# Expert weights split into 2-byte halves inside the attention loop, in place, on ScalarE and GpSimd

## The chip, the cores and the metric
One Trainium2 chip; the program runs on 8 cores at once. The time is device microseconds of the slowest core. Profiles are of one execution, on its slowest core.

## What is computed
Two transformer layers on x of 2 x 1024 tokens with 128 features. Layer 0 has 16 heads of size 64 over 1024 tokens and a feed-forward part whose weights come quantised:

```python
x = _layernorm(x + _L0_attn_ref(x, ...), axis=-1)
x = _layernorm(x + _L0_ffn_ref(x, ...), axis=-1)
x = _layernorm(x + _L1_attn_ref(x, ...), axis=-1)
x = _layernorm(x + _L1_ffn_ref(x, ...), axis=-1)
```

The last part is a mixture of experts: a shared one and eight routed ones, all computed for every token and weighted by the gates of the two best.

```python
shared = jnp.maximum(normed @ sw1 + sb1, 0.0) @ sw2 + sb2
probs = jax.nn.sigmoid(flat @ router_w.T)
scores, idx = jax.lax.top_k(probs, TOPK)
h = jnp.maximum(jnp.einsum('td,edh->teh', flat, ew1) + eb1[None, :, :], 0.0)
eo = jnp.einsum('teh,eho->teo', h, ew2) + eb2[None, :, :]
routed = jnp.einsum('teo,te->to', eo, comb)
```

Each expert has a first weight of 128 x 512 and a second of 512 x 128, in 4-byte floats.

## The kernel before, in words
Four cores share a batch element; each does the whole of layer 0's attention and feed-forward for its element and then its own 256 tokens of layer 1. The order of work on each engine is written out by hand, with semaphores between the engines.

`attend_heads` is the long part, the attention loop. Its unit is `G` (256 of them, `ALL`): one head, one half of the queries (512) and one block of 128 keys. Eight units make a step, four steps a pair of heads. For each unit TensorE makes the scores (`scores`, L291 and L298), a product for the row maxima eleven units ahead (`max_scores`, L280, into two banks in turn), and the products with V five and six units behind (`times_v`, L319 and L321). ScalarE takes the exponential (L423). The probabilities are split in two 2-byte halves: the upper half is read in place, the low half is subtracted by GpSimd in units 0, 2, 3, 5 and 6 of a step (L580) and by VectorE in units 1, 4 and 7 (L520), each engine in order. VectorE reduces the maxima (`reduce`, L440): the maximum product of unit t waits until the reduce of t - 2 is done. At the end of a step it also negates them (L446), and SP sends that row into the query tile (`load_row`). GpSimd adds and scales the outputs of a step in unit 7 (`add_o`, L555 and L558). At places in `X_AT` come the projections of the next pair of heads (L240 to L242, taken by ScalarE L376 and VectorE L451), the turning of the outputs (L249, L380) and the product with wp (L256, L459). VectorE dequantises the feed-forward weights in units 98, 106, 114 and 122 (L481); GpSimd stages the weights of the next pair in unit 12 of 32 (`stage`).

`load_later` (L203) sends the loads that nobody needs soon from SP: 26 of them, spread evenly over 31 steps. They are eight small ones and then, for each of nine experts (`FFNS` = 9, the shared one first), the first and the second weight, 256 KB each. Three engines later wait for all of them (`later_counts`).

`rest_of_layers` has the stages after the loop. VectorE normalises (`leave`, L973; L1026), TensorE transposes (L747, L845). The experts' weights are split here. GpSimd goes over the nine second weights after its additions of the bias: scale by 64 in place (L715), cast to a 2-byte half (L717), subtract for the low half (L719). ScalarE and VectorE split the first weights of experts 1 to 8 into two halves that keep the 4-byte format fp32r (`split_w1`, L882 and L978), in a ring of three. Three of these come before the experts, the other five in their loop. The first weight of the shared expert is used whole (L849).

For each expert n from 1 on TensorE makes 12 first products of 256 columns (`first_product`, L824 to L826: four blocks, low by high, high by low, high by high), then the 24 second products of 128 columns of the expert before (`second_product`, L836 to L838). ScalarE applies the bias and the maximum with zero (L936), VectorE splits the result (`split_r`, L1074) and adds each expert's output with its gate (`take`, L1081 and L1085). The gates come from a sigmoid (L939) and a selection on VectorE; L1065 divides them by 64.

```python
for G in range(ALL + LAGS[1] + 1):
    if G < ALL:
        scores(G)
    if G + MAX_AHEAD < ALL:
        max_scores(G + MAX_AHEAD)
    if (use := x_at(G)) in x_use:
        use_x(use)
    for g, lag in enumerate(LAGS):
        if 0 <= G - lag < ALL:
            times_v(G - lag, g)
```

## Time and profile before

| | us |
|---|---|
| median of 3 runs | 417.36 (417.06 to 417.72) |
| span of the profiled execution, slowest core | 415.2 |
| spans of the eight cores | 412.8 to 415.2 |
| attention loop, first exponential to last product with V | 33 to 334 |
| feed-forward and layer 1's attention | 334 to 380 |
| experts and the end | 380 to 415 |

The profiled execution's own time outside its span is not listed; the median of the runs stands 2.2 us above the span. In the rows below PE is TensorE's matmul, PEld its weight load, DVE VectorE, ACT ScalarE, POOL GpSimd and SP SyncE. L followed by a number is a line of the kernel. Buffer numbers are left out of names, so the tiles of one family share a name.

### The profile page before, as it was taken

Reading aid. Unit: us, or ns where it says so; the run is one execution under the profiler, and the core shown is the slowest. Engines: PE = TensorE matmul, PEld = TensorE weight load, DVE = VectorE, ACT = ScalarE, POOL = GpSimd, SP = SyncE. Lnnn points to the kernel's source line nnn. Section 1 sums busy time; section 2 is a strip of 40 time slices with the busy share of each in tenths; the row PEclk is TensorE's granted clock in tenths of the full one; section 3 lists DMA queues with packets and bytes.
Section 4 is the critical chain, followed back from the end, with each engine's and each line's share of the span. In section 5 each row is a group of like instructions: output and inputs, shape, how many; then the busy total and the mean of one; then the engine's idle time right before and its main releaser. Section 6 shows DMA issues by size and latency. Waiting matters only on the chain.

```text
span 415.2 us, 12315 instructions; the slowest of 8 cores (412.8 to 415.2 us)
## 1 busy us (share of the span) xinstructions
PE 389.8 (94%) x3738; PEld 274.8 (66%) x3738; DVE 356.8 (86%) x674; ACT 257.5 (62%) x492; POOL 265.4 (64%) x293
## 2 busy tenths in 40 slices
PE   5988999999999999999999999999999988797895
PEld 5744665676667666756766676667667765667895
DVE  4789898899999999999899999988998766685886
ACT  2746665665675666566656766665666765664764
POOL 1335698687678768686877687676786614998000
PEclk9899999999999999999999999999999999999999
DMA  6640162133013401431331144105300000000000
GB/s 202 165 98 0 25 150 59 28 84 79 5 29 78 125 5 36 112 85 28 84 97 28 27 104 103 29 18 123 94 27 27 27 3 0 10 5 2 2 3 13
DMA packets 24063, 23.00 MB, mean 55 GB/s; under 512 B 6969, under 2 KB 15682, under 8 KB 24002
## 3 DMA queue, kind: packets, MB, share of 16 engines
q1 hardware_dynamic: 23426, 21.11, 20.7%
q10 hardware_dynamic: 576, 1.11, 1.0%
q8 instruction: 34, 0.56, 0.5%
q14 instruction: 27, 0.22, 0.2%
HBM read 9.34 MB, written 0.13 MB: 23 GB/s over the span
## 4 chain that ended last, share of the span: by engine, by line
PE 84%; DVE 6%; issue 4%; DMA 3%; ACT 2%; DVEq 0%; ACTq 0%; SPq 0%
PE bank_m L280 14%; PE bank_o L319 13%; PE bank_s L298 13%; PE bank_s L291 12%; PE bank_o L321 7%; PE bank_x L256 3%; DVE maxes L440 3%; PE bank_x L240 2%; PE bank_s L740 2%; PE bank_x L242 2%; PE bank_x L249 2%; PE bank_x L241 2%; PE bank_s L734 2%; DMA probs<-in_xt 1%; DMA qb<-negmax 1%
## 5 line engine op out<-in xcount | busy, mean ns | idle before, releaser
L423 ACT ACTIVATE probs<-bank_s 128x512 f32<-128x512 f32 x256 | 153.1, 598 | 89.3 <-PE bank_s L298 82.9
L580 POOL TENSOR_TENSOR probs_lo<-probs 128x512 f16<-128x512 f32 x157 | 168.9, 1087 | 57.0 <-ACT probs L423 56.7
L440 DVE TENSOR_REDUCE maxes<-bank_m 128x1 f32<-128x512 f32 x256 | 168.7, 681 | 13.2 <-PE bank_m L280 10.8
L319 PE MATMUL bank_o<-arena,probs 128*128 128x129 f16 x1024 | 122.5, 220 | 0.0
L321 PE MATMUL bank_o<-arena,probs_lo 128*128 128x65 f16 x1024 | 115.6, 192 | 0.0
L319 PEld LDWEIGHTS bank_o<-arena,probs 128*128 128x128 bf16 x1024 | 93.8, 98 | 25.7 <-issue 7.3
L321 PEld LDWEIGHTS bank_o<-arena,probs_lo 128*128 128x128 f16 x1024 | 91.4, 98 | 21.7
L280 PE MATMUL bank_m<-ka,qa 128*128 128x512 f16 x256 | 97.1, 380 | 4.8 <-DVE maxes L440 4.0
L298 PE MATMUL bank_s<-qb,kb 65*128 65x512 bf16 x256 | 97.6, 381 | 1.2 <-DMA qb<-negmax 1.2
L291 PE MATMUL bank_s<-qa,ka 128*128 128x512 f16 x256 | 96.9, 378 | 0.0
L520 DVE TENSOR_TENSOR probs_lo<-probs 128x512 f16<-128x512 f32 x99 | 90.9, 920 | 3.4 <-ACT probs L423 3.1
L280 PEld LDWEIGHTS bank_m<-ka,qa 128*128 128x128 f16 x256 | 28.7, 112 | 45.4 <-issue 22.0
L558 POOL TENSOR_TENSOR o_pair<-o_pair,rden 128x256 f32<-128x256 f32 x31 | 19.2, 619 | 19.1 <-DVE rden L465 17.0
L298 PEld LDWEIGHTS bank_s<-qb,kb 65*128 65x128 f16 x256 | 24.8, 97 | 3.1 <-issue 2.4
L291 PEld LDWEIGHTS bank_s<-qa,ka 128*128 128x128 f16 x256 | 24.7, 96 | 1.5 <-issue 1.3
L555 POOL TENSOR_TENSOR o_pair<-o_parts 128x256 f32<-128x256 f32 x31 | 24.1, 778 | 1.4 <-ACT o_parts L388 1.4
L388 ACT COPY o_parts<-bank_o 128x258 f32<-128x258 f32 x64 | 23.6, 369 | 1.4 <-PE bank_o L321 1.4
L256 PEld LDWEIGHTS bank_x<-wp,o_turned 128*128 128x128 f32 x128 | 16.5, 191 | 2.4 <-issue 0.4
L256 PE MATMUL bank_x<-wp,o_turned 128*128 128x128 f32 x128 | 16.9, 275 | 0.3 <-ACT o_turned L380 0.3
L1074 DVE TENSOR_TENSOR rectified_lo<-rectified 128x256 f16<-128x256 f32 x36 | 13.4, 430 | 2.2 <-ACT rectified L936 1.8
L376 ACT CAST tq_hi<-bank_x 128x512 f16<-128x512 f32 x15 | 8.8, 586 | 10.3 <-PE bank_x L242 10.3
L715 POOL TENSOR_SCALAR moe_w<-moe_w 128x512 f32<-128x512 f32 x9 | 14.7, 1636 | 0.0
(248 smaller groups left out, 536.2 us busy)
## 6 DMA issues: line engine op xcount, KB each, us to landing
moe_w<-in_moe_w SPq DMA_DIRECT2D x18, 256.0 KB
qa<-tq_hi SPq DMA_DIRECT2D x32, 128.0 KB, 2.3
ka<-tk_hi SPq DMA_DIRECT2D x16, 128.0 KB, 2.3
ka<-tk_lo SPq DMA_DIRECT2D x16, 128.0 KB, 2.4
kb<-tk_hi SPq DMA_DIRECT2D x16, 128.0 KB, 2.3
qb<-tq_lo SPq DMA_DIRECT2D x16, 128.0 KB, 2.4
probs<-in_xt ACTq DMA_DIRECT2D x2, 256.0 KB, 4.8
probs<-in_wv ACTq DMA_DIRECT2D x1, 512.0 KB, 8.6
```

What stands on the lines that cost most here:

```text
L256: last = nc.tensor.matmul(x_bank(use)[:, t * P:(t + 1) * P], o_turned[:, t * P:(t + 1) * P], wp[:, use[2], :], start=True, stop=True)
L280: nc.tensor.matmul(bank_m[t % 2][:], queries, ka[b][:, half(j % HALVES)], start=True, stop=True).then_inc(m_filled, 1)
L291: nc.tensor.matmul(bank, ka[b][:, keys], qa[b][:, half(c)], start=True, stop=False)
L298: nc.tensor.matmul(bank, kb[b][0:E + 1, keys], qb[b][0:E + 1, half(c)], start=False, stop=True).then_inc(s_filled, 1)
L319: nc.tensor.matmul(bank[:, at:at + 2 * E + 1], hi[:, qs], v[:, 0:2 * E + 1], start=(kt == 0 and j == 0), stop=False, skip_group_check=True)
L321: last = nc.tensor.matmul(bank[:, at:at + E + 1], probs_lo[:, G % RING, qs], v[:, 0:E + 1], start=False, stop=(kt == UNITS - 1), skip_grou ...
L388: nc.scalar.copy(o_parts[:, step % 2, 2 * g:2 * g + 2, :], bank_o[n % 3][:, 0:2 * (P + 1)].rearrange("p (t v) -> p t v", t=2)).then_inc(o_ ...
L423: nc.scalar.activation(probs[:, G % RING, :], bank_s[G % 2][:], ACT.Exp, scale=SCALE).then_inc(exp_done, 1)
L440: nc.vector.tensor_reduce(maxes[:, n % 2, j // HALVES, j % HALVES:j % HALVES + 1], bank_m[t % 2][:], AX.X, ALU.max).then_inc(m_reduced, 1)
L520: nc.vector.tensor_tensor(probs_lo[:, G % RING, :], p, hi, ALU.subtract).then_inc(lo_dve, 1)
L555: nc.gpsimd.tensor_tensor(o, parts[:, :, 0:E], parts[:, :, E + 1:P + 1], ALU.add).then_inc(o_added, 1)
L580: nc.gpsimd.tensor_tensor(probs_lo[:, G % RING, :], p, hi, ALU.subtract).then_inc(lo_pool, 1)
```

## The change
Weights are split where they lie. The second weights are shifted by one slot and the first ones by one slot beyond the shared expert's, so that the 2-byte halves of expert n go to the slot before its source: the upper half (float16) in the first 1 KB of the slot, the low one (bfloat16) in the second. ScalarE casts in unit 6 of a step (`HI_AT`), GpSimd subtracts in unit 1 (`LO_AT`), from unit 86 and 89 on: 17 of each, for eight first and nine second weights. Each of the 18 loads has a semaphore of its own, and ScalarE waits for it. The loads go out one per step. Scaling by 64 and the division of the gates are gone, and so are the splits in `rest_of_layers`. The activations that meet the first weights (`nt_hi`, `nt_lo`) become float16. The two halves of wv, used only before the loop, share their place with free slots.

```diff
@@ attend_heads
+    EXPERTS = len(keep["moe_in"][0])
+    HI_AT = {78 + 16 * n + 8 * part: (part, n) for n in range(EXPERTS) for part in range(2) if n or part}
+    LO_AT = {81 + 16 * n + 8 * part: (part, n) for n in range(EXPERTS) for part in range(2) if n or part}
...
-                loads, parts = keep["later"], STEPS - 1
-                for dst, src, done, free, count in loads[n * len(loads) // parts:(n + 1) * len(loads) // parts]:
+                for dst, src, done, free, count in keep["later"][n:n + 1]:
...
+            def make_weights_hi(part, n):
+
+                high, split = keep["w_high"][part], keep["w_split"][part]
+                done = n if part else n - 1
+                act.wait_ge(keep["moe_in"][part][n], 16)
+                if done:
+                    act.wait_ge(split, done)
+                nc.scalar.copy(keep["w_hi"][part](n), keep["w_source"][part](n)).then_inc(high, 1)
...
                     if rest == 0 and 1 <= step <= STEPS:
                         take_o(2 * (step - 1) + g)
+                if G in HI_AT:
+                    make_weights_hi(*HI_AT[G])
...
+            def make_weights_lo(part, n):
+
+                count = n + 1 if part else n
+                pool.wait_ge(keep["w_high"][part], count)
+                nc.gpsimd.tensor_tensor(keep["w_lo"][part](n), keep["w_source"][part](n), keep["w_hi"][part](n),
+                                        ALU.subtract).then_inc(keep["w_split"][part], 1)
...
                 if G % 32 == STAGE_AT and G // 32 + 2 < PAIRS:
                     stage(G // 32 + 2)
+                if G in LO_AT:
+                    make_weights_lo(*LO_AT[G])
...
@@ rest_of_layers
-            for done, count in keep["later_counts"]:
-                pool.wait_ge(done, 16 * count)
-            for n in range(FFNS):
-                nc.gpsimd.tensor_scalar(w2[:, n], w2[:, n], W2_SCALE, None, ALU.mult).then_inc(w2_scaled, 1)
-                pool.wait_ge(w2_scaled, n + 1)
-                nc.gpsimd.tensor_copy(w2_hi[:, n], w2[:, n]).then_inc(w2_high, 1)
-                pool.wait_ge(w2_high, n + 1)
-                nc.gpsimd.tensor_tensor(w2_lo[:, n], w2[:, n], w2_hi[:, n], ALU.subtract).then_inc(w2_split, 1)
...
-                hi, lo = (w[:, n % W1_RING, f * P:(f + 1) * P] for w in (w1_hi, w1_lo))
+                hi, lo = (w(n)[:, f * P:(f + 1) * P] for w in (w1_hi, w1_lo))
...
-            for done, count in keep["later_counts"]:
-                act.wait_ge(done, 16 * count)
-            for n in range(1, W1_RING + 1):
-                split_w1(n)
...
-                if 1 <= n < FFNS - W1_RING:
-                    split_w1(n + W1_RING)
...
-            split_w1(1)
             leave(1)
-            split_w1(2)
...
-                then(nc.vector.tensor_scalar(weight[:], comb[:, :, 0:NE], 1 / W2_SCALE, None, ALU.mult))
...
-                    last = nc.vector.scalar_tensor_tensor(out=acc[:, i, :], in0=sums, scalar=1 / W2_SCALE, in1=x_own[:, i, :],
-                                                          op0=ALU.mult, op1=ALU.add)
+                    last = nc.vector.tensor_tensor(acc[:, i, :], sums, x_own[:, i, :], ALU.add)
...
-                if 1 <= n < FFNS - W1_RING:
-                    dve.wait_ge(h_filled, NF * (n + 1))
-                    split_w1(n + W1_RING)
...
@@ build
+        w2_first = sb("moe_w2_first", [P, F])
+        sb("unused", [P, 3 * F])
+        w2_slots = sb("moe_w2", [P, FFNS, F])
+        w1_slot = lambda n: keep["moe_w1"][:, n, :]
+        w2_slot = lambda n: w2_slots[:, n - 1, :] if n else w2_first[:]
+        keep["w_source"] = (lambda n: w1_slot(n + 1 if n else 0)), (lambda n: w2_slot(n + 1))
+        keep["w_hi"] = [(lambda n, slot=slot: slot(n)[:, 0:F // 2].bitcast(F16)) for slot in (w1_slot, w2_slot)]
+        keep["w_lo"] = [(lambda n, slot=slot: slot(n)[:, F // 2:F].bitcast(BF16)) for slot in (w1_slot, w2_slot)]
```

## Rows read from the trace of the kernel before

**Rows 1.** The page, busy us of each engine, share of the span and instructions.
```profile
PE 389.8 (94%) x3738; PEld 274.8 (66%) x3738; DVE 356.8 (86%) x674; ACT 257.5 (62%) x492; POOL 265.4 (64%) x293
```
**Rows 2.** The page, the chain that ended last, shares by engine.
```profile
PE 84%; DVE 6%; issue 4%; DMA 3%; ACT 2%; DVEq 0%; ACTq 0%; SPq 0%
```
**Rows 3.** Busy time by stretch: PE, PEld, DVE, ACT, POOL, granted clock, DMA share, GB/s.
```profile
220.00:260.00 40.00, 39.78 (x411) 26.94 (x409) 36.97 (x62) 26.24 (x50) 30.00 (x34) 1.00 0.28 69
```
**Rows 4.** Timeline, ScalarE: exponentials of units 120, 128, 152 and 160 (start, duration).
```profile
175.33 0.60 ACT L423 ACTIVATE probs<-bank_s 128x512 f32<-128x512 f32 x1 [0.40 <-PE bank_s L298]
...
184.09 0.60 ACT L423 ACTIVATE probs<-bank_s 128x512 f32<-128x512 f32 x1 [0.61 <-PE bank_s L298]
...
213.94 0.60 ACT L423 ACTIVATE probs<-bank_s 128x512 f32<-128x512 f32 x1 [0.40 <-PE bank_s L298]
...
222.26 0.60 ACT L423 ACTIVATE probs<-bank_s 128x512 f32<-128x512 f32 x1 [0.40 <-PE bank_s L298]
```
**Rows 5.** Timeline, GpSimd, the step of units 152 to 159.
```profile
215.67 3.48 POOL L580 TENSOR_TENSOR probs_lo<-probs 128x512 f16<-128x512 f32 x3
220.00 2.05 POOL L580 TENSOR_TENSOR probs_lo<-probs 128x512 f16<-128x512 f32 x2 [0.85 <-ACT probs L423]
```
**Rows 6.** Timeline, VectorE, the same step.
```profile
216.05 1.20 DVE L520 TENSOR_TENSOR probs_lo<-probs 128x512 f16<-128x512 f32 x1
...
219.46 0.69 DVE L520 TENSOR_TENSOR probs_lo<-probs 128x512 f16<-128x512 f32 x1
220.07 2.11 DVE L440 TENSOR_REDUCE maxes<-bank_m 128x1 f32<-128x512 f32 x3
```
**Rows 7.** Timeline, TensorE, the same step.
```profile
218.00 0.38 PE L280 MATMUL bank_m<-ka,qa 128*128 128x512 f16 x1 [0.16 <-DVE maxes L440]
...
220.78 0.38 PE L298 MATMUL bank_s<-qb,kb 65*128 65x512 bf16 x1
221.00 0.38 PE L280 MATMUL bank_m<-ka,qa 128*128 128x512 f16 x1
```
**Rows 8.** Timeline, VectorE: a dequantisation (unit 122), a low half (unit 137).
```profile
179.17 0.66 DVE L481 SCALAR_TENSOR_TENSOR ffn_w<-moe_w,ffn_w 128x256 f32<-128x256 int32 x1
...
196.56 0.68 DVE L520 TENSOR_TENSOR probs_lo<-probs 128x512 f16<-128x512 f32 x1
```
**Rows 9.** Timeline after the loop, VectorE normalising, and GpSimd beside it.
```profile
337.42 1.11 DVE L81 TENSOR_SCALAR arena<-x_tokens,ln_in_mv,ln_in_rstd 128x128 f32<-128x128 f32 x4
...
356.38 2.49 DVE L973 TENSOR_SCALAR x_tokens<-x_tokens,ln_out_mean_var,ln_out_rstd 128x128 f32<-128x128 f32 x4
...
356.17 1.16 POOL L719 TENSOR_TENSOR moe_w_lo<-moe_w,moe_w_hi 128x512 f16<-128x512 f32 x1 [0.15 <-POOL moe_w_hi L717]
```
**Rows 10.** Timeline, VectorE, before and inside the experts.
```profile
378.54 1.27 DVE L1026 TENSOR_SCALAR moe_normed<-x_own,ln_moe_mean_var,ln_moe_rstd 128x128 f32<-128x128 f32 x1
...
389.70 0.17 DVE L1065 TENSOR_SCALAR weights<-comb 128x16 f32<-128x16 f32 x1
390.12 0.49 DVE L1081 SCALAR_TENSOR_TENSOR moe_sum<-bank_s,x_own 128x128 f32<-128x128 f32 x2 [0.24 <-DVE weights L1065]
```
**Rows 11.** Timeline, TensorE, the first of the second products of expert 2.
```profile
392.30 0.22 PE L836 MATMUL bank_s<-moe_w_hi,rectified_lo 128*128 128x128 f16 x1 [0.49 <-DVE rectified_lo L1074]
```
**Rows 12.** Chain that ended last: first and second products of one expert begin (start, us).
```profile
403.27 0.17 PE bank_a L824
...
404.74 0.07 PE bank_s L836
...
406.10 0.17 PE bank_a L824
```
**Rows 13.** The page: busy and mean ns, idle before and what ended it.
```profile
L423 ACT ACTIVATE probs<-bank_s 128x512 f32<-128x512 f32 x256 | 153.1, 598 | 89.3 <-PE bank_s L298 82.9
```
**Rows 14.** Timeline, SP: a load of weights, in the step with the most DMAs before it.
```profile
176.86 0.58 SPq L209 DMA_DIRECT2D moe_w<-in_moe_w  x1
```
**Rows 15.** By stretch, columns as in rows 3.
```profile
179.50:180.00 0.50, 0.50 (x10) 0.47 (x10) 0.50 (x2) 0.42 (x1) 0.50 (x2) 1.00 0.00 0
```

More of the change, by code:

```diff
@@ L149, in attend_heads @@
         wv_raw = probs[:, 4:6, :].rearrange("p k n -> p (k n)")
-        wv_hi, wv_lo = (sb(f"wv_{part}", [P, H * E], F32R)[:] for part in ("hi", "lo"))
+        wv_hi, wv_lo = keep["wv_hi"][:], keep["wv_lo"][:]
         bp_rows = sb("bp_rows", [P, P], F32)[:]
@@ L592, in rest_of_layers @@
     h, h_turned, fc1, fc2 = keep["h"], keep["h_turned"], ffn["w1"], ffn["w2"]
-    w1, w2, bias2 = keep["moe_w1"], keep["moe_w2"], keep["moe_b2"]
+    w1, bias2 = keep["moe_w1"], keep["moe_b2"]
+    (w1_hi, w2_hi), (w1_lo, w2_lo), (w1_split, w2_split) = keep["w_hi"], keep["w_lo"], keep["w_split"]
     T = X.shape[1]
@@ L597, in rest_of_layers @@
     NF = fc2.shape[1]
-    FFNS = w2.shape[1]
+    FFNS = len(keep["moe_in"][0])
     NE = FFNS - 1
@@ L627, in rest_of_layers @@
         n_tok, nt = sb("moe_normed", [P, OWN, P]), sb("moe_normed_t", [P, S])
-        prob, comb, weight = sb("gates", [P, OWN, NE]), sb("comb", [P, OWN, FFNS]), sb("weights", [P, OWN, NE])
+        prob, comb = sb("gates", [P, OWN, NE]), sb("comb", [P, OWN, FFNS])
         top, top_at = sb("top8", [P, OWN, NE]), sb("top8_at", [P, OWN, NE], U32)
@@ L634, in rest_of_layers @@
         comb_t = sb("comb_t", [FFNS, S])
-        w1_hi, w1_lo = (sb(f"moe_w1_{part}", [P, W1_RING, w1.shape[2]], F32R) for part in ("hi", "lo"))
-        w2_hi, w2_lo = (sb(f"moe_w2_{part}", [P, FFNS, NF, P], F16) for part in ("hi", "lo"))
         r_lo = sb("rectified_lo", [P, 2, NF, S], F16)
-        nt_hi, nt_lo = (sb(f"moe_nt_{part}", [P, S], F32R) for part in ("hi", "lo"))
+        nt_hi, nt_lo = (sb(f"moe_nt_{part}", [P, S], F16) for part in ("hi", "lo"))
         r = sb("rectified", [P, 2, NF, S])
@@ L835, in second_product @@
                         hi = upper(r[:, n % 2, f, own(i)])
-                        nc.tensor.matmul(y_sums(n, i), r_lo[:, n % 2, f, own(i)], w2_hi[:, n, f, :], start=(f == 0), stop=False)
-                        nc.tensor.matmul(y_sums(n, i), hi, w2_lo[:, n, f, :], start=False, stop=False)
-                        last = nc.tensor.matmul(y_sums(n, i), hi, w2_hi[:, n, f, :], start=False, stop=(f == NF - 1))
+                        high, low = (w(n)[:, f * P:(f + 1) * P] for w in (w2_hi, w2_lo))
+                        nc.tensor.matmul(y_sums(n, i), r_lo[:, n % 2, f, own(i)], high, start=(f == 0), stop=False)
+                        nc.tensor.matmul(y_sums(n, i), hi, low, start=False, stop=False)
+                        last = nc.tensor.matmul(y_sums(n, i), hi, high, start=False, stop=(f == NF - 1))
                     last.then_inc(y_filled, 1)
@@ L1131, in build @@
                 "cols": sb("cols", list(a["cols"].shape)), "w_once": sb("w_once", [P, 4, P]),
[L1132 removed]
+                "moe_w1": sb("moe_w1", [P, FFNS + 1, F]), "moe_b2": sb("moe_b2", [FFNS, P])}
+        with ExitStack() as early:
+            keep["wv_hi"], keep["wv_lo"] = (early.enter_context(nc.sbuf_tensor(f"wv_{part}", [P, a["wv"].shape[1]], F32R))
+                                            for part in ("hi", "lo"))
+        w2_first = sb("moe_w2_first", [P, F])
[6 more added lines that the diff above has]
+        keep["w_lo"] = [(lambda n, slot=slot: slot(n)[:, F // 2:F].bitcast(BF16)) for slot in (w1_slot, w2_slot)]
+        keep["w_high"], keep["w_split"] = ([sem(f"moe_w{part}_{of}_ready") for part in (1, 2)] for of in ("hi", "lo"))
+        keep["moe_in"] = [[sem(f"moe_w{part}_{n}_in") for n in range(FFNS)] for part in (1, 2)]
         ffn = {"w1": sb("ffn_w1", [P, F]), "w2": sb("ffn_w2", [P, NF, P]), "b2_row": sb("ffn_b2", [P, P])}
         EARLY = FFNS - 3
[L1136 removed]
+        ffn.update(q1=w1_slot(EARLY + 1).bitcast(I32), q2=w2_slot(EARLY + 1).bitcast(I32).rearrange("p (f n) -> p f n", n=P),
                    w_in=sem("ffn_weights_in"), parts=4, dequantised=sem("ffn_dequantised"))
[L1138 to L1139 removed]
+        keep["w_raw"] = {"q": keep["moe_w1"][:, EARLY + 2:, :].rearrange("p n f -> p (n f)"),
+                         "k": w2_slots[:, EARLY + 1:, :].rearrange("p n f -> p (n f)")}
         keep["ffn"], keep["staged"] = ffn, sem("weights_staged")
@@ L1150, in build @@
             free = (None, 0) if n < EARLY else (ffn["dequantised"], ffn["parts"]) if n == EARLY else (keep["staged"], pairs)
-            later.append((keep["moe_w1"][:, n, :], a["moe_w1"][n], rest_in, *free))
-            later.append((keep["moe_w2"][:, n, :, :], a["moe_w2"][n].rearrange("(f p) o -> p f o", p=P), rest_in, *free))
+            w1_to, w2_to = (source(n) for source in keep["w_source"])
+            later.append((w1_to, a["moe_w1"][n], keep["moe_in"][0][n], *free))
+            later.append((w2_to.rearrange("p (f o) -> p f o", o=P), a["moe_w2"][n].rearrange("(f p) o -> p f o", p=P), keep["moe_in"][1][n], *free))
         keep["later"] = later
-        keep["later_counts"] = [(ffn["w_in"], 4), (keep["cols_in"], 2), (rest_in, len(later) - 6)]
+        keep["later_counts"] = [(ffn["w_in"], 4), (keep["cols_in"], 2), (rest_in, 2), (keep["moe_in"][0][0], 1)]
         H = a["wv"].shape[1] // (P // 2)
```

19 lines of the change are left out of this document (3 added, 16 removed).

## The prediction
> **What bounds the kernel now.** I read the busy shares first. TensorE is busy 94% of the span, VectorE 86%, ScalarE 62%, GpSimd 64% [rows 1], and the chain that ended last is TensorE for 84% [rows 2]. The stretch from 220 to 260 us says how that goes inside the attention loop: TensorE 39.78 of 40 us, but VectorE 36.97 [rows 3], so a second engine stands right behind the first. One unit of the loop takes 1.0 us of TensorE; every eight units make a step. On top come projections, transposes and output products in three of four steps; the fourth has none, and I call it light. Its length is the distance of the first exponentials of two steps, 222.26 - 213.94 = 8.32 us [rows 4].
>
> In the light step I read the two elementwise engines side by side. GpSimd makes three low halves in a row, 215.67 to 219.15 [rows 5]; VectorE's own low half starts at 216.05 and needs 1.20 us, where the one at 219.46, with GpSimd idle (its next starts at 220.00), needs 0.69 [rows 5, 6]. The long one ends 0.5 us after GpSimd's first could have ended (two of these take 2.05 us [rows 5]). So a VectorE op with both inputs in SBUF waits for the whole GpSimd op in flight. And the wait reaches TensorE: the maximum product at 218.00 stands behind VectorE's reduce [rows 7]. A light step therefore runs at VectorE's pace, not at TensorE's. The dequantisation tests this: one op of 0.66 us at 179.17 [rows 8] made its light step 184.09 - 175.33 = 8.76 us [rows 4], 0.44 more. The Trainium skill, SBUF — State Buffer, section Who interferes with whom, has a lock here: a VectorE op with two SBUF inputs and a GpSimd op that reads SBUF shut each other out, and whichever starts first keeps the port. That speaks against this change, and the trace agrees (1.20 against 0.69 us).
>
> **What goes away at the end.** GpSimd's 27 instructions on the second weights, nine of each of three kinds, run from 350 us to 383 us beside the layers after attention. They are not waited for themselves, but they hold VectorE up at two places on the path.
> - At 356.38 four normalising ops take 2.49 us [rows 9]; four of the same shape with GpSimd idle take 1.11 us (337.42). GpSimd's op from 356.17 lasts to 357.33. TensorE's transposes wait for the fourth. Gain 1.38.
> - At 378.54 one such op takes 1.27 us [rows 10]; one of the four above costs 0.28 and the start of its successor some 0.1 more. The second such op and both of TensorE's transposes come behind it. Gain 0.9 to 1.0.
> - Scaling by 64 falls away, and with it the op on the gates at 389.70; the next VectorE op came at 390.12 [rows 10]. Without it that one starts 0.42 earlier, and TensorE's product at 392.30, which had idled 0.49 on this engine's queue [rows 11], moves by 0.4.
> - First products of an expert change from 4-byte to 2-byte operands. Now 12 of them take 404.74 - 403.27 = 1.47 us, and the 24 two-byte second products 406.10 - 404.74 = 1.36 us, 56.7 ns for 128 columns [rows 12]. The trace has no two-byte product of 256 columns. Bounds: not below two times 56.7 less the fixed part, 108 ns (half of the 0.22 us between two of 512 columns, 220.78 and 221.00 [rows 7], is 110); not above today's 122 ns. I take 110, the shape's nearest rows on both sides: 12 x 110 = 1.32, gain 0.15 per expert. It counts for the last five experts, 0.8 (0 to 0.9); the first three wait for VectorE anyway.
> - VectorE loses eight splits of about 0.6 to 0.7 us and ScalarE eight casts. Five of the eight lie between the experts. TensorE has almost no idle time after 392.30, so I give them 0.2 (0 to 0.5), for the low halves of expert 3 coming earlier. The three before lie beside other waits: nothing.
>
> Sum of the end: 1.38 + 0.95 + 0.4 + 0.8 + 0.2 = 3.7 us, bounds 2.6 to 4.3. What is late next there is the gate selection on VectorE behind its sigmoid table, which stays as it is and absorbs the gain of the first two experts.
>
> **What comes into the loop.** 17 casts on ScalarE (one at each unit 6 of a step, units 86 to 214) and 17 subtractions on GpSimd (unit 1, 89 to 217), so in every step of that part.
> - ScalarE: a cast of 512 columns is at most an exponential's 0.60 us. ScalarE idles 89.3 us ahead of its 256 exponentials, 0.35 us each, nearly all of it for TensorE [rows 13], so what a cast pushes back is made good within two units. Behind a late exponential stand VectorE's low half of the same unit and the score product two units (2 us) later. Cost nothing; the cover is that idle time, and without it 17 x 0.6 less 17 x 0.35, 4 us.
> - GpSimd: 1.03 (the low half's duration [rows 5]) to 1.16 us (the present split, 356.17 [rows 9]). In light steps GpSimd has no gap: its three low halves end at 219.15, its slack to the next is 0.85 us. With the new op behind unit 0 they end near 220.3. VectorE's low half of unit 4, which asks at 219.46, then waits until 220.3, 0.7 longer. The reduce behind it starts at 220.76 in place of 220.07 and ends at 221.44; TensorE's maximum product of unit 7 needs it and stood at 221.00 [rows 6, 7]. So 0.55 us for each light step, less than 0.7 by the slack, more than what the dequantisation would give in proportion (0.46). There are five (units 88, 120, 152, 184, 216): 2.7 us, bounds 0 (VectorE gets in first and nothing queues) to 3.5.
> - The other twelve steps are TensorE's: four have a gap where the waiting VectorE op at unit 4 costs nothing until 0.7; in the four with one projection the VectorE op of unit 1 starts at 196.56 [rows 8] almost together with the new op. I give 0.1 in all.
> - SP: the 26 late loads go one per step and not spread over 31. The wait on ScalarE for a pair of weights is new; behind it would stand the exponentials and with them TensorE. In the tightest step the load goes out at 176.86 and the DMA engines are idle from 179.50 [rows 14, 15]; the cast would come 5 us after the issue, at 182. Cost nothing. The waits of SP for free slots are over long before.
> - TensorE's clock is granted at 1.00 in the loop [rows 3], its upper level of 2.4 GHz. Nothing in the change adds an idle stretch there of a microsecond; no term.
>
> **Sum.** -3.7 + 2.8 = -0.9 us. The sum is against a span of 415.2 us; the median of the runs, 417.36, lies 2.2 us above it, by what surrounds a span and by the scatter between runs, and I carry that over: 417.36 - 0.9 = 416.5 us.
>
> **Rivals.**
> 1. The lock doesn't reach the bound: VectorE takes its turn before GpSimd's third op, or the light steps have slack that I don't see. For it: the dequantisation passed only 0.44 of 0.66 on. Against: VectorE's maximum 218.00. Loop cost 0 to 1, so 413.7 to 414.7, say 414.
> 2. The two-byte products run no faster and the splits gave nothing: end gain 2.7, loop 2.8, so 417.4. Against it: two-byte products keep to their columns at 128 and at 512 alike. The Trainium skill, TensorE: Matmul & The Clock Gate, section Back-to-back issue gap, counts columns alone (262 cycles for 256, 109 ns), so by it both forms cost the same; the trace's 122 ns for the 4-byte form does not agree, and the measurement decides.
> 3. Slower: the new GpSimd op also gets the port before VectorE's low half of unit 1 in the four one-projection steps. The two stand within 0.1 us of each other (that low half, 196.56, runs its plain 0.68 now). Then it waits 1.1 us, of which the step's gap takes some 0.4: 4 x 0.7 = 2.8, and a light step that also takes a second wait costs 0.8, 5 x 0.8 = 4.0. Loop 6.8 less 3.7: 420.4. It decides above a loop cost of 4.5 us.
> 4. The new wait on ScalarE: if a load lands later than 5 us after its issue, each of four steps pays 1 us or more, 418 to 420.
>
> **Chances.** My forecast 0.45 (of it 0.27 faster, 0.18 no change, since it lies near the bound; own range 415.6 to 417.4), rival one 0.25, two 0.12, three 0.15, four 0.03. A measurement of this kernel tells 0.2% (0.83 us, so 416.53) from no change. Faster is 0.27 + 0.25 = 0.52, same 0.18 + 0.12 = 0.30, slower 0.18. The range from 413.8 to 418.0 leaves out the far end of rival one and most of three.
>
> **What would show it.** After the change the normalising ops at the two places take 1.1 and 0.4 us; the stretch after the loop is 3.7 us shorter; the expert's 12 first products take 1.32 us; light steps from unit 88 are 8.9 us and later ones 8.3; the low half of unit 4 takes 1.4 us there. Wrong would be: light steps of 8.3 (rival one), one-projection steps longer by 0.5 us than now (rival three), an idle ScalarE ahead of a cast with a DMA as its releaser (rival four), or a shorter end than 2.6 us.

## The result and the profile after

The changed kernel takes 419.20 us (median of 4 runs) against 417.21 us for the kernel before (6 runs beside them): ratio 1.0047, 95% interval 1.0029 to 1.0064. It is slower by 2.3 times the 0.2% that a measurement can tell. The forecast was 416.5 us with a range up to 418.0. Two more runs took 435 and 436 us in a slower state, in which two of the cores show a granted clock of 0.93, and every median, ratio and interval in this document leaves such runs out. A ratio can differ by up to 0.2% from the quotient of the two medians that stand beside it.

The profiled execution of the changed kernel took 418.69 us, with a span of 416.9 us (415.2 before). The page's busy line, the chain that ended last, and four groups of instructions (busy, mean ns of one, idle before and its releaser):

```profile
PE 387.7 (93%) x3738; PEld 269.5 (65%) x3738; DVE 350.7 (84%) x665; ACT 260.3 (62%) x501; POOL 262.9 (63%) x283
...
PE 74%; DVE 9%; issue 7%; DMA 4%; ACT 3%; POOL 1%; SPq 0%; DVEq 0%; ACTq 0%; POOLq 0%
...
L600 POOL TENSOR_TENSOR probs_lo<-probs 128x512 f16<-128x512 f32 x157 | 169.4, 1093 | 35.4 <-ACT probs L434 35.1
...
L533 DVE TENSOR_TENSOR probs_lo<-probs 128x512 f16<-128x512 f32 x99 | 92.9, 939 | 5.6 <-ACT probs L434 4.5
...
L282 PE MATMUL bank_m<-ka,qa 128*128 128x512 f16 x256 | 97.1, 380 | 8.1 <-DVE maxes L453 6.6
...
L566 POOL TENSOR_TENSOR moe_w<-moe_w 128x512 bf16<-128x512 f32 x16 | 25.0, 1563 | 0.0
```

Every engine but ScalarE is busy for less time than before [rows 1], and the time is longer. Less work is not what counts here: TensorE's share of the chain fell from 84 to 74% while VectorE's rose from 6 to 9% [rows 2], and TensorE's maximum products now stand 6.6 us behind VectorE's maxima, 4.0 before:

```profile
L280 PE MATMUL bank_m<-ka,qa 128*128 128x512 f16 x256 | 97.1, 380 | 4.8 <-DVE maxes L440 4.0
```

The new subtraction takes 1.56 us on average, not the 1.03 to 1.16 of its bounds: two of the 17 run their plain 1.16 us, the others start while a VectorE operation has the port and take 1.60 to 1.71.

**Where the time went**, from the distances of the first exponentials of the steps of eight units, medians over the eight cores. "Light" are units 88, 120, 152, 184 and 216; "96, 104" the two steps with these first units; "last" is 248 to 255; "loop" the sum from unit 80 on; "end" the time from the exponential of unit 255 to the end of the span:

```
after - before, us   light   96,104   others   last    loop    end
                     2.67    1.20     0.5      0.57    5.0    -3.4
```

The end came close to its forecast (3.4 for 3.7) and so did the light steps (2.67 for 2.7). The rest of the loop was forecast at 0.1 and costs 2.3, and that turns the sign. Most steps have the same length on all cores to 0.02 us, but a few scatter, steps 104 and 200 above all (step 104 from 9.15 to 9.78 us before and from 9.72 to 10.23 after), so a difference of 0.1 to 0.3 us there says little.

**A light step**, units 152 to 159, on the timeline of the kernel after, ScalarE, GpSimd, VectorE and TensorE in turn:

```profile
215.84 1.33 ACT L434 ACTIVATE probs<-bank_s 128x512 f32<-128x512 f32 x2
...
225.45 0.60 ACT L434 ACTIVATE probs<-bank_s 128x512 f32<-128x512 f32 x1 [0.68 <-PE bank_s L300]
...
218.30 1.04 POOL L600 TENSOR_TENSOR probs_lo<-probs 128x512 f16<-128x512 f32 x1
219.30 1.61 POOL L566 TENSOR_TENSOR moe_w<-moe_w 128x512 bf16<-128x512 f32 x1
220.87 4.48 POOL L600 TENSOR_TENSOR probs_lo<-probs 128x512 f16<-128x512 f32 x4
...
218.69 1.20 DVE L533 TENSOR_TENSOR probs_lo<-probs 128x512 f16<-128x512 f32 x1
...
222.10 1.36 DVE L533 TENSOR_TENSOR probs_lo<-probs 128x512 f16<-128x512 f32 x1
...
224.20 0.38 PE L282 MATMUL bank_m<-ka,qa 128*128 128x512 f16 x1 [0.40 <-DVE maxes L453]
```

The second exponential of the first line begins 0.60 before its end, at 216.57: the step lasts 8.88 us, 8.32 before [rows 4]. GpSimd has no gap left from 218.30 to 225.35. The low half of unit 4, plain 0.69 before [rows 6], takes 1.36 behind it, and TensorE idles 0.40 us ahead of the maximum product that needs the reduce after it.

**Steps 96 and 104**, to which the forecast gave next to nothing. VectorE in step 96 of the kernel before, the low half of unit 97 and the dequantisation:

```profile
147.28 1.21 DVE L520 TENSOR_TENSOR probs_lo<-probs 128x512 f16<-128x512 f32 x1
...
149.61 0.41 DVE L481 SCALAR_TENSOR_TENSOR ffn_w<-moe_w,ffn_w 128x256 f32<-128x256 int32 x1
```

VectorE and then GpSimd in steps 96 and 104 of the kernel after:

```profile
147.38 1.55 DVE L533 TENSOR_TENSOR probs_lo<-probs 128x512 f16<-128x512 f32 x1
...
150.05 1.18 DVE L494 SCALAR_TENSOR_TENSOR ffn_w<-moe_w,ffn_w 128x256 f32<-128x256 int32 x1
...
158.71 1.54 DVE L533 TENSOR_TENSOR probs_lo<-probs 128x512 f16<-128x512 f32 x1
...
160.78 0.65 DVE L494 SCALAR_TENSOR_TENSOR ffn_w<-moe_w,ffn_w 128x256 f32<-128x256 int32 x1
...
147.34 1.04 POOL L600 TENSOR_TENSOR probs_lo<-probs 128x512 f16<-128x512 f32 x1
148.34 1.61 POOL L566 TENSOR_TENSOR moe_w<-moe_w 128x512 bf16<-128x512 f32 x1
149.91 2.22 POOL L600 TENSOR_TENSOR probs_lo<-probs 128x512 f16<-128x512 f32 x2
...
158.54 1.16 POOL L566 TENSOR_TENSOR moe_w<-moe_w 128x512 bf16<-128x512 f32 x1
```

In step 96 the low half of unit 97 takes 1.55 us in place of 1.21; what it waits for is GpSimd's low half of unit 96, begun 0.04 us ahead of it, and not the new subtraction. The dequantisation took 0.41 us before and takes 1.18, because GpSimd's low half from 149.91 has the port. That is 0.77 us more, and the step is 0.81 us longer. In step 104 the subtraction starts at 158.54, 0.17 before VectorE's low half, which takes 1.54 us in place of its plain 0.68; the dequantisation behind it is not held up (0.65). This is the mechanism of rival three, and step 104 is one of its four one-projection steps, the only one of them that holds a dequantisation too. In the other three it does not happen, on any core: there VectorE's low half comes first, as in step 136,

```profile
199.07 0.68 DVE L533 TENSOR_TENSOR probs_lo<-probs 128x512 f16<-128x512 f32 x1
```

Step 112 also holds a dequantisation behind a subtraction. On six cores VectorE's low half takes 0.93 us or less there and the step keeps its 10.22 us; on the two others it takes 1.53 and 1.60, and the step 10.43 and 10.49.

**The last step** is 7.64 us in place of 7.07 on every core, though no new instruction stands in it. GpSimd's multiplication of a head's output and VectorE's next low half, before and then after; the last row is TensorE's turn of that output:

```profile
326.81 0.61 POOL L558 TENSOR_TENSOR o_pair<-o_pair,rden 128x256 f32<-128x256 f32 x1 [0.20 <-ACT probs L423]
...
326.83 2.59 DVE L520 TENSOR_TENSOR probs_lo<-probs 128x512 f16<-128x512 f32 x2 [0.63 <-ACT probs L423]
```

```profile
331.68 0.88 POOL L578 TENSOR_TENSOR o_pair<-o_pair,rden 128x256 f32<-128x256 f32 x1 [0.51 <-ACT probs L434]
...
331.40 1.71 DVE L533 TENSOR_TENSOR probs_lo<-probs 128x512 f16<-128x512 f32 x2 [0.64 <-ACT probs L434]
...
332.81 0.63 PE L251 MATMUL bank_x<-ident,o_pair 128*128 128x128 f32 x4 [0.64 <-POOL o_pair L578]
```

Before, GpSimd starts 0.02 us ahead of VectorE and VectorE waits. After, VectorE has the port first, GpSimd idles 0.51 instead of 0.20, and TensorE waits 0.64 us for its result. The Trainium skill, SBUF — State Buffer, section Who interferes with whom, says that issue order and not the shape of the operations decides who blocks; the trace agrees: the two operations are the same ones in both kernels, and 0.02 us change which is held up. Ahead of this place nothing differs: in both kernels GpSimd's addition starts 0.61 us before the same exponential and VectorE's low half 0.70 us behind it.

**The end**, VectorE and then TensorE of the kernel after:

```profile
361.52 1.12 DVE L974 TENSOR_SCALAR x_tokens<-x_tokens,ln_out_mean_var,ln_out_rstd 128x128 f32<-128x128 f32 x4
...
382.30 0.35 DVE L1020 TENSOR_SCALAR moe_normed<-x_own,ln_moe_mean_var,ln_moe_rstd 128x128 f32<-128x128 f32 x1
...
394.86 0.22 PE L847 MATMUL bank_s<-moe_w,rectified_lo 128*128 128x128 f16 x1 [0.37 <-DVE moe_sum L1077]
...
405.11 0.27 PE L834 MATMUL bank_a<-moe_nt_hi,moe_w 128*128 128x256 f16 x1
405.22 0.27 PE L835 MATMUL bank_a<-moe_nt_lo,moe_w 128*128 128x256 f16 x1
...
406.42 0.22 PE L847 MATMUL bank_s<-moe_w,rectified_lo 128*128 128x128 f16 x1
```

The four normalising operations take 1.12 us (2.49 before [rows 9]), the one before the experts 0.35 (1.27 [rows 10]), and the 12 first products 406.42 - 405.11 = 1.31 us (1.47 [rows 12]).

### The profile page after: what moved, and what is told of

It reads as the page before. It is cut to its first block, busy times and chain, and to the rows that moved or that the text cites. A ratio compares the mean times of both kernels' runs of the same rounds, so it can differ in the third digit from the quotient of the medians.

```text
span 416.9 us, 12318 instructions; the slowest of 8 cores (415.2 to 416.9 us)
## 1 busy us (share of the span) xinstructions
PE 387.7 (93%) x3738; PEld 269.5 (65%) x3738; DVE 350.7 (84%) x665; ACT 260.3 (62%) x501; POOL 262.9 (63%) x283
## 3 DMA queue, kind: packets, MB, share of 16 engines
q10 hardware_dynamic: 576, 1.11, 1.0%
## 4 chain that ended last, share of the span: by engine, by line
PE 74%; DVE 9%; issue 7%; DMA 4%; ACT 3%; POOL 1%; SPq 0%; DVEq 0%; ACTq 0%; POOLq 0%
PE bank_m L282 13%; PE bank_o L321 12%; PE bank_s L300 11%; PE bank_s L293 11%; PE bank_o L323 6%; DVE maxes L453 5%; PE bank_x L258 3%; DMA qb<-negmax 2%; PE bank_x L251 2%; PE bank_x L242 2%; PE bank_s L744 2%; PE bank_x L244 1%; PE bank_x L243 1%; DMA probs<-in_xt 1%; PE bank_s L750 1%
## 5 line engine op out<-in xcount | busy, mean ns | idle before, releaser
L533 DVE TENSOR_TENSOR probs_lo<-probs 128x512 f16<-128x512 f32 x99 | 92.9, 939 | 5.6 <-ACT probs L434 4.5
L575 POOL TENSOR_TENSOR o_pair<-o_parts 128x256 f32<-128x256 f32 x31 | 25.8, 834 | 1.9 <-ACT o_parts L390 1.9
L566 POOL TENSOR_TENSOR moe_w<-moe_w 128x512 bf16<-128x512 f32 x16 | 25.0, 1563 | 0.0
```

The costliest lines, as they stand in the source:

```text
L533: nc.vector.tensor_tensor(probs_lo[:, G % RING, :], p, hi, ALU.subtract).then_inc(lo_dve, 1)
L566: nc.gpsimd.tensor_tensor(keep["w_lo"][part](n), keep["w_source"][part](n), keep["w_hi"][part](n), ALU.subtract).then_inc(keep["w_split"][ ...
L575: nc.gpsimd.tensor_tensor(o, parts[:, :, 0:E], parts[:, :, E + 1:P + 1], ALU.add).then_inc(o_added, 1)
```

## The experiments

Theory: GpSimd's 17 subtractions cost the loop 5 us, in the light steps by using up GpSimd's time, in steps 96 and 104 by holding VectorE up, above all together with a dequantisation; the end's gain is the port that GpSimd leaves free. Rivals: ScalarE's casts, the earlier loads, or a backlog handed from one step to the next. For each kernel the table at the end of this section has the steps.

**1. The subtractions away.** TensorE reads high halves in their place.

```diff
-                if done:
-                    act.wait_ge(split, done)
...
-                if G in LO_AT:
-                    make_weights_lo(*LO_AT[G])
...
-    (w1_hi, w2_hi), (w1_lo, w2_lo), (w1_split, w2_split) = keep["w_hi"], keep["w_lo"], keep["w_split"]
+    (w1_hi, w2_hi), (w1_lo, w2_lo), (w1_split, w2_split) = keep["w_hi"], keep["w_hi"], keep["w_high"]
```

> The changed kernel without the 17 subtractions on GpSimd: the low halves of the experts' weights are not made, and TensorE reads the high halves in their place. If GpSimd's subtractions cost the loop its time, every step from unit 88 on is as in the kernel before (light steps 8.3 us, the step of unit 96 at 10.5), the loop is shorter than in the changed kernel by 4.5 to 5.3 us, and the whole is 3 to 3.5 us under the kernel before (ratio 0.992). If the casts on ScalarE, or the loads that go out one per step, cost it, the light steps stay at 8.9 us and the whole at the changed kernel's time (ratio 1.005).

Measured 414.24 us against 417.11, ratio 0.9927 (0.9906 to 0.9948). The five light steps are 0.02 us longer than before in all, steps 96 and 104 not longer, and the loop 0.3 us. All casts and loads are still there, so the loop's cost is the subtractions', and the casts cost 0.3 us at most. ScalarE's new wait for the subtraction before is left out here too; it is left out in experiment 6 as well, where the light steps keep their 2.67 us, so it is not what costs.

**2. The casts away.** The subtraction reads the upper two bytes of the source, TensorE low halves for high ones.

```diff
-                if G in HI_AT:
-                    make_weights_hi(*HI_AT[G])
...
-                pool.wait_ge(keep["w_high"][part], count)
+                pool.wait_ge(keep["moe_in"][part][n], 16)
...
-                nc.gpsimd.tensor_tensor(keep["w_lo"][part](n), keep["w_source"][part](n), keep["w_hi"][part](n),
+                nc.gpsimd.tensor_tensor(keep["w_lo"][part](n), keep["w_source"][part](n),
+                                        keep["w_source"][part](n).bitcast(BF16).rearrange("p (q two) -> p q two", two=2)[:, :, 1],
```

> The changed kernel without the 17 casts on ScalarE: the high halves are not made, the subtractions read the upper 2 bytes of the source in their place, TensorE reads the low halves only. GpSimd waits for the loads itself. If the subtractions cost the loop its time: light steps 8.9 us, the whole within 0.3 us of the changed kernel (ratio 1.005). If the casts do: light steps 8.3 us, ratio 0.992.

Measured 418.16 us, ratio 1.0030 (1.0014 to 1.0046). Light steps +2.1 in place of +2.7, steps 96 and 104 +0.94, last +0.57. GpSimd in the light step of unit 88 here, and the same subtraction in the kernel after:

```profile
140.22 1.49 POOL L564 TENSOR_TENSOR moe_w_first<-moe_w 128x512 bf16<-128x512 f32 x1
```

```profile
139.38 1.61 POOL L566 TENSOR_TENSOR moe_w_first<-moe_w,moe_w_first 128x512 bf16<-128x512 f32 x1
```

The light step is 0.12 us cheaper than in the kernel after, and so is the subtraction, with the same VectorE operation ahead of it; where nothing holds it up it takes 1.04 us here and 1.16 there. The gain goes with the subtraction's other second input, not with the missing cast. So this kernel doesn't isolate the casts; experiment 1 does.

**3. The loads alone, in the kernel before.**

```diff
-                loads, parts = keep["later"], STEPS - 1
-                for dst, src, done, free, count in loads[n * len(loads) // parts:(n + 1) * len(loads) // parts]:
+                for dst, src, done, free, count in keep["later"][n:n + 1]:
```

> The kernel before with one late load per step and nothing else changed. If the order of the loads is innocent, every step is as before within 0.1 us and the time the same (ratio 1.000). If denser loads or their place on SP's queue delay the rows for the query tile, steps from unit 8 on lengthen, 0.5 to 1 us in all (ratio 1.002).

Measured 417.40 us, ratio 1.0004 (0.9988 to 1.0021): the loads cost nothing that shows.

**4. The dequantisations moved ahead of the subtractions.**

```diff
-    DEQUANT_AT, STAGE_AT = (98, 106, 114, 122), 12
+    DEQUANT_AT, STAGE_AT = (50, 54, 66, 82), 12
```

> The changed kernel with the four dequantisations of VectorE in units 50, 54, 66 and 82 and not in 98, 106, 114 and 122. If the steps of units 96, 104 and 120 lose their 0.8, 0.4 to 0.7 and 0.4 us because a subtraction on GpSimd and a dequantisation meet on VectorE's two-input port, those steps become 10.5, 9.3 and 8.9 us and the whole gains 1.2 to 1.8 us on the changed kernel (ratio 1.001 to 1.002 to the kernel before). If they lose it by something else in that stretch, such as the loads of the first experts, they stay.

Measured 418.27 us, ratio 1.0017 (0.9999 to 1.0034). Steps 96 and 104 are back to the length of before within 0.06 us, step 120 loses 0.2 of its 0.4, and step 56 pays 0.34 for the dequantisations put there. VectorE in steps 96 and 104 of this kernel:

```profile
148.57 1.55 DVE L533 TENSOR_TENSOR probs_lo<-probs 128x512 f16<-128x512 f32 x1
...
150.64 2.00 DVE L453 TENSOR_REDUCE maxes<-bank_m 128x1 f32<-128x512 f32 x3
...
159.23 0.67 DVE L533 TENSOR_TENSOR probs_lo<-probs 128x512 f16<-128x512 f32 x1
```

The low half of unit 97 is held up as much as ever (1.55 us) and the step loses 0.05 us: its slack takes that wait. It is the second one, the dequantisation's, that made it long. The low half of unit 105 now comes ahead of the subtraction and runs its plain 0.67.

**5. The same move in the kernel before**, with one load per step, as a control (the edits of 3 and 4 together).

> Control: the kernel before with the dequantisations at units 50, 54, 66 and 82 and one load per step. Theory (the dequantisations cost time only where they meet the subtractions): as before within 0.2 us apart from 0.1 to 0.2 us less in steps 104 and 120, ratio 0.999 to 1.001. Rival (they cost time in any kernel, so moving them is a gain of its own): 1.2 us less, ratio 0.997.

Measured 417.94 us against 417.16, ratio 1.0005 (0.9987 to 1.0023). By the trace the loop gains 0.8 us (step 104 0.3, step 120 0.4) and step 56 loses 0.3; the runs can't tell. So a dequantisation costs a little in any kernel, but in steps 96 and 104 the 1.2 us of the changed kernel need the subtractions as well.

**6. Only the five subtractions of the light steps; and 7. only the twelve others.** The rest is as in 1. The edit of 6; 7 has the opposite condition:

```diff
-                if G in LO_AT:
+                if G in LO_AT and G % 32 == 25:
                     make_weights_lo(*LO_AT[G])
```

> Leaves out the twelve subtractions of the steps with projections (TensorE reads high halves in place of all low halves). Theory (each subtraction in a step without projections costs about 0.55 us, and steps 96 and 104 lose time through their own subtractions): steps 88, 120, 152, 184 and 216 stay longer by 0.4 to 0.6 us, 2.5 to 2.7 in all, steps 96 and 104 go back to the length of before, and the time is about 417.0 us, ratio 0.999. Rival (step 96 is longer because step 88 hands it a backlog): step 96 keeps its 0.8 us and the time is near 418.2.

> Leaves out the five subtractions of the steps without projections, and keeps the twelve others. Theory: steps 88, 120, 152, 184 and 216 have the length of before; step 96 keeps 0.8 us and step 104 0.4 us, the others 0.1 each at most; the time is about 415.5 us, ratio 0.996. Rival (backlog from step 88): nothing is left in step 96 and the time is near 414.5. Open in both: whether the last step is 7.07 or 7.64 us.

With the five: 419.64 us against 417.81, ratio 1.0024 (0.9996 to 1.0052). With the twelve: 417.24 us, ratio 0.9972 (0.9953 to 0.9991). Light steps +2.67 and 0.01. But step 96 is 0.90 us longer in the first, where it has no subtraction of its own, and 0.76 in the second, where step 88 has none. VectorE in step 96, the low half of unit 97 and the dequantisation, with the five and then with the twelve:

```profile
148.76 1.55 DVE L531 TENSOR_TENSOR probs_lo<-probs 128x512 f16<-128x512 f32 x1
...
151.44 1.27 DVE L492 SCALAR_TENSOR_TENSOR ffn_w<-moe_w,ffn_w 128x256 f32<-128x256 int32 x1
```

```profile
147.73 1.20 DVE L531 TENSOR_TENSOR probs_lo<-probs 128x512 f16<-128x512 f32 x1
...
150.06 1.18 DVE L492 SCALAR_TENSOR_TENSOR ffn_w<-moe_w,ffn_w 128x256 f32<-128x256 int32 x1
```

In the second the low half of unit 97 takes 1.20 us, as in the kernel before, and only the dequantisation is held up, for 0.77 us more than there. Both theory and rival were half right. Either the backlog of step 88 or a subtraction of its own brings the dequantisation behind a GpSimd operation, and either alone is enough for the whole loss; both together cost no more. Step 104 does need its own subtraction (-0.02 without it, +0.48 with it; on all cores the low half of unit 105 takes 0.68 us without it and 1.54 with it).

**8. The 0.02 us of the last step.** The wait that ends last is put last, so that GpSimd's multiplication starts a little sooner.

```diff
-                pool.wait_ge(o_added, 2 * step + 1)
                 pool.wait_ge(rden_ready, step + 1)
+                pool.wait_ge(o_added, 2 * step + 1)
```

> The kernel after with the two waits ahead of GpSimd's multiplication of a head's output in the other order, so that the wait that ends last stands last and the multiplication starts some 0.02 to 0.1 us earlier. Theory (the last step is longer because GpSimd's multiplication comes 0.02 us too late for its port): the last step goes from 7.64 back to 7.07 us on all cores, the other steps stay, time about 418.9 us, ratio 1.0035. Rival (the last step is longer for another reason, such as what the steps ahead of it leave behind): 7.64 stays and the time is that of after, 419.4.

The last step went to 7.01 us on all cores. But the multiplication now starts 0.06 us later wherever the reciprocal is what comes last, and every light step pays that (0.62 for 0.56); by the trace the loop gained 0.3 us, and the time didn't: 420.20 us against 417.81, ratio 1.0064 (1.0042 to 1.0087), where 1.0035 was expected; the interval overlaps that of the kernel after. The mechanism was shown and the time missed.

**9. What the end's gain is made of.** The kernel before without GpSimd's three operations on each second weight; TensorE reads upper halves of the unsplit weights.

```diff
-            for n in range(FFNS):
-                nc.gpsimd.tensor_scalar(w2[:, n], w2[:, n], W2_SCALE, None, ALU.mult).then_inc(w2_scaled, 1)
...
-                nc.gpsimd.tensor_copy(w2_hi[:, n], w2[:, n]).then_inc(w2_high, 1)
...
-                nc.gpsimd.tensor_tensor(w2_lo[:, n], w2[:, n], w2_hi[:, n], ALU.subtract).then_inc(w2_split, 1)
```

> The kernel before without GpSimd's scaling, copying and subtracting of the second expert weights after the loop (TensorE reads upper halves of the unsplit weights). Theory (these operations hold the port that the normalising operations of VectorE need): the four normalising operations take 1.1 us each, not 2.5, worth 1.4 us, and the later adding of the bias is short too, worth 0.9 us; the loop is as before; time about 415.0 us, ratio 0.9945. Rival (the normalising operations got faster in the changed kernel because of the weights' layout or VectorE's own missing splits): they stay at 2.5 us and the time is within 0.3 us of 417.2.

Measured 416.28 us against 417.81, ratio 0.9953 (0.9929 to 0.9976). The stretch after unit 255 is 80.41 us (median of the cores, 82.75 before, 79.32 in the changed kernel). VectorE at the two places, the first row being four operations in 1.11 us together:

```profile
356.65 1.11 DVE L965 TENSOR_SCALAR x_tokens<-x_tokens,ln_out_mean_var,ln_out_rstd 128x128 f32<-128x128 f32 x4
...
377.45 0.35 DVE L1018 TENSOR_SCALAR moe_normed<-x_own,ln_moe_mean_var,ln_moe_rstd 128x128 f32<-128x128 f32 x1
```

So 2.34 of the 3.4 us are the port that GpSimd no longer takes, with VectorE's own splits and the four-byte products still in place.

**10. The work where there is room.** Nothing is left out: the dequantisations as in 4, and the five subtractions moved from the light steps behind a pair of GpSimd's low halves in the step after (the last one to unit 244).

```diff
+    for light in [G for G in LO_AT if G % 32 == 25]:
+        LO_AT[244 if light == 217 else light + 11] = LO_AT.pop(light)
+        HI_AT[light + 6] = HI_AT.pop(light - 3)
```

> The kernel after with two things moved and nothing left out: the four dequantisations to units 50, 54, 66 and 82, and the subtractions of the five steps without projections (units 89, 121, 153, 185, 217) to units 100, 132, 164, 196 and 244, each behind a pair of GpSimd's low halves, their casts with them. Theory (a subtraction costs time where GpSimd has no gap, and where it pushes VectorE's low half and dequantisation together): steps 88, 120, 152, 184 and 216 have the length of before, steps 96 and 104 exceed it by 0.3 us at most, the other steps with two subtractions by 0.1 to 0.3 each, the loop is 0.3 to 1.5 us longer than before, the end stays 3.4 shorter: 414.6 to 415.8 us against 417.2, ratio 0.9935 to 0.9975. Rival (every subtraction costs its 0.3 to 0.5 us wherever it stands): no gain on after beyond the 1.2 us of the dequantisations, 418.2, ratio 1.002.

Measured 415.67 us against 417.16, ratio 0.9964 (0.9947 to 0.9980): faster than both kernels. The loop is 0.6 us longer than before, which is what the last step costs.

**11. The same with the two waits in the other order everywhere; and 12. with that order in the last step alone.**

```diff
-                pool.wait_ge(o_added, 2 * step + 1)
-                pool.wait_ge(rden_ready, step + 1)
+                waits = [(o_added, 2 * step + 1), (rden_ready, step + 1)]
+                for done, count in (waits[::-1] if step == STEPS - 3 else waits):
+                    pool.wait_ge(done, count)
```

> As the kernel above, with the two waits ahead of GpSimd's multiplication in the other order. Theory: the last step is 7.0 us whatever the one above shows, and each step without projections is 0.06 us longer than there; if the one above has 7.64 in its last step this one is 0.3 us faster, if it has 7.07 this one is 0.3 us slower.

> The kernel e7_out_of_light with the two waits in the other order for one multiplication alone, the one of the last step (unit 247). Theory (0.02 us decide there who gets the port): the last step goes from 7.64 to 7.0 us and every other step keeps its length, so that the loop from unit 80 on is 0.1 to 0.2 us longer than in the kernel before; time about 415.1 us, ratio 0.995. Rival (the last step keeps 7.64 because something else holds the multiplication, or a step behind it gives the time back): the time of e7_out_of_light, ratio 0.9964.

Everywhere: 416.44 us against 417.16, ratio 0.9991 (0.9974 to 1.0008); the last step is 7.01, but steps 56 and 64 lose 1.3 us together, so the change everywhere does harm. In the last step alone: 415.03 us against 417.44, ratio 0.9945 (0.9921 to 0.9969), the best of all that leave nothing out. GpSimd's multiplication and VectorE's low half there, and the light step's and step 96's GpSimd rows:

```profile
328.42 0.61 POOL L582 TENSOR_TENSOR o_pair<-o_pair,rden 128x256 f32<-128x256 f32 x1
...
328.50 2.52 DVE L536 TENSOR_TENSOR probs_lo<-probs 128x512 f16<-128x512 f32 x2 [0.63 <-ACT probs L437]
...
216.63 3.48 POOL L604 TENSOR_TENSOR probs_lo<-probs 128x512 f16<-128x512 f32 x3
...
148.95 1.61 POOL L569 TENSOR_TENSOR moe_w<-moe_w 128x512 bf16<-128x512 f32 x1
150.52 2.04 POOL L604 TENSOR_TENSOR probs_lo<-probs 128x512 f16<-128x512 f32 x2
152.51 1.61 POOL L569 TENSOR_TENSOR moe_w_first<-moe_w,moe_w_first 128x512 bf16<-128x512 f32 x1
```

The multiplication now leads by 0.08 us, and the light step has the 3.48 us of three low halves of before [rows 5]. Step 96 carries two subtractions of 1.61 us and is, with step 88 before it, no longer than in the kernel before (8.59 + 10.19 against 8.32 + 10.45 us): the second one fills what was an idle stretch. The intervals of 10 and 12 overlap; that 12 is the better one rests on the last step in the trace, 7.01 against 7.64 us.

All kernels together, differences to the kernel before in us, from one traced execution each, medians over the cores (in 1, 6 and 7 the exponential of unit 248 starts 0.3 later while that of unit 255 does not move, so step 240 is 0.3 longer and the last one 0.3 shorter). "Sum" adds the loop, steps 56 and 64 where something was moved there, and the end, and the last column is the ratio less one times 417.3:

```
                       light  96,104   last   loop   56,64    end    sum   runs
after                   2.7    1.2     0.6     5.0            -3.4    1.5    2.0
1  no subtractions      0.0   -0.1    -0.3     0.3            -3.4   -3.2   -3.0
2  no casts             2.1    0.9     0.6     3.6            -3.4    0.2    1.3
3  loads in before      0.0   -0.1     0.0    -0.3             0.0   -0.3    0.2
4  dequant. moved       2.5    0.0     0.6     3.6     0.3    -3.4    0.5    0.7
5  same in before      -0.4   -0.3     0.0    -0.8     0.3     0.3   -0.2    0.2
6  five subtractions    2.7    0.9    -0.3     3.9            -3.4    0.5    1.0
7  twelve others        0.0    1.2    -0.3     1.8            -3.4   -1.6   -1.2
8  waits turned         3.0    1.2    -0.1     4.7     0.1    -3.4    1.4    2.7
9  no splits in before  0.0    0.1     0.0     0.0            -2.3   -2.3   -2.0
10 out of light steps   0.7   -0.4     0.6     0.6     0.3    -3.4   -2.5   -1.5
11 10, waits turned     1.0   -0.1    -0.1     0.7     1.3    -3.4   -1.4   -0.4
12 10, one turned       0.7   -0.3    -0.1    -0.1     0.3    -3.4   -3.2   -2.3
```

The kernels come in nearly the same order in both columns. The runs lie 0.1 to 1.3 us above the sum, 0.6 on average; an interval is about 0.8 us to each side, the loop of one execution differs by up to 1 us between cores, and where the rest lies is open.

## Why the prediction was wrong

- **What bounds the loop:** right. Both VectorE and GpSimd stand right behind TensorE, and the wait of a VectorE operation for a GpSimd operation in flight is the currency of the whole case. In the loop it meets operations with two inputs in SBUF; at the end it meets the normalising operations too, which read one tile and two columns (2.49 against 1.12 us).
- **The end, -3.7:** 3.4. The contention was 2.34 for 2.33 (experiment 9). The bounds of the terms add up to 2.7 and 4.2, not 2.6 and 4.3. Two terms were a little too large, which the trace shows and no experiment takes apart: dropping the op on the gates and all up to the second product of expert 2 gave 0.3 for 0.4, and everything behind it 0.9 for 1.0 (measured from the exponential of unit 255: that product moves by 2.6 us, the end by 3.4). The two-byte product of 256 columns has a pitch of 0.11 us, as taken; the lower bound of 108 ns does not follow from the rows it names, as a straight line through 56.7 ns for 128 columns and 220 for 512 gives 111. The Trainium skill, TensorE: Matmul & The Clock Gate, section Back-to-back issue gap, has 262 cycles for 256 columns, by estimate 109 ns at 2.4 GHz; the two-byte form agrees, where the four-byte one took 122.
- **Light steps, 0.55 each:** 0.56, with the low half of unit 4 at 1.36 us (1.4 forecast). The working takes 0.7 us for the wait of that low half where its own rows (219.46 to 220.3) give 0.84; it measured 0.67. Step 120 paid 0.39, since the dequantisation had already made it longer; with the dequantisations elsewhere it pays 0.60 (8.92 us in experiment 4, 8.32 in 5). The size of the subtraction was wrong (1.56 us, bounds 1.03 to 1.16), because it too can lose the port; in a light step that changed nothing.
- **"I give 0.1 in all" for the other twelve steps: this is the step that failed.** They cost 1.7 us, 1.2 of it in steps 96 and 104. The prediction took the slack of each step and put one wait against it. It read the dequantisations only as a yardstick for the light steps and not as a second tenant of the same slack: each stands one unit behind a new subtraction (98, 106, 114 and 122 behind 97, 105, 113 and 121). The slack of step 96 was already in use: without the dequantisation's wait the low half's 1.55 us costs 0.05 us (experiment 4), and with the low half at its old 1.20 us the dequantisation's 0.77 us cost 0.76 (experiment 7). Not every such pair costs, though: step 112 keeps its 10.22 us on the six cores where VectorE's low half comes through.
- **ScalarE's casts at nothing:** right within 0.3 us, the loop of experiment 1.
- **The last step, not in the account at all:** 0.57 us, a tie of 0.02 us between two old operations. Experiments 8 and 12 show that the order at the port is the cause. What tipped it is open: it was won in the kernels before and in experiments 1, 3, 5, 6, 7 and 9, and lost after and in 2, 4 and 10, whatever the length of the steps ahead of it. The four that lost it are those that keep all 17 subtractions; how these reach that place no run shows.
- **SP, the loads, the wait on ScalarE:** no cost, as forecast (experiment 3); rival four is out, no cast waited for a DMA.
- **Rivals:** three has the right mechanism and was wrong on where it strikes. It charged each of steps 104, 136, 168 and 200 with 0.7 us; they took 0.39, 0.12, 0.11 and 0.15, and only in step 104 did GpSimd get the port first (the low half of unit 1 takes 1.54 us there and its plain 0.68 in the other three). The dearest step, 96, was not on its list. It had 0.15 of the chance. Its point of decision, a loop cost of 4.5 us, was passed with 5.0 only by the 0.57 us of the last step, of which it says nothing: luck.

## What to carry to other kernels

Slack is spent once: before work goes into a gap, list everything that already leans on that gap, and count what two waits in one step cost, not each by itself. Where two engines share a port, the same operation is free behind a pair of operations where its engine would idle and costs half a microsecond in the light step before, so placing counts more than the number of operations: moving nine of them with their casts, and turning two waits once, made of a change that loses 0.5% one that gains 0.5%.

## What the runs showed that was not expected

Two operations that want the port within 0.02 us of each other come out in the same order on all eight cores of a kernel, but an edit far away can turn that order, here for 0.57 us. The order of two waits ahead of one GpSimd operation moves its start by 0.06 us, later or earlier by which of the two ends last. A GpSimd subtraction of 512 columns that costs 1.16 us alone averaged 1.56 us here, and was 0.12 us shorter with the upper two bytes of the source as its second input. And a subtraction in step 96 and a backlog from step 88 cost 0.76 and 0.90 us by themselves and 0.81 us together: such losses don't add.
